# One product with C on GpSimd, and the residual sum in PSUM, in a state-space stage

## The diff under test

The scan of chunk 3 writes its states over its inputs in SBUF instead of over its decays in PSUM. GpSimd, and no longer VectorE, multiplies them with C, in place, between its inputs of chunks 6 and 7, and TensorE sums that chunk from there; GpSimd's inputs of chunk 7, which reuse the buffer, wait for that sum. Besides, the residual sum is written back to the PSUM tile that it reads, and the statistics and the normalisation read it there.

```diff
--- before.py
+++ after.py
@@ -57,6 +57,7 @@
 SCANS = QUADS * HALF
 BC = 2 * STATE
 RING_IN, RING_OUT = 4, 2
+POOL_CHUNK = 3
 
 EXPERTS, TOP, FF = 16, 4, 512
 FT = FF // P
@@ -195,7 +196,6 @@
         yg = carve(HALF, SEQ)
         dbl_s = carve(SEQ)
         reset = carve(SG, 1)
-        y_mam = carve(TPB, D)
         x3 = carve(TPB, D)
         in_wt = carve(2 * INNER)
         tap_w = carve(TAPS, INNER)
@@ -342,6 +342,7 @@
         b_loaded = [sem(f"b_broadcast{j}") for j in range(2)]
         c_loaded = [sem(f"c_broadcast{j}") for j in range(2)]
         dA_done, dBu_done = sem("decay_ready"), sem("input_ready")
+        hp_done = sem("pool_state_times_c")
         scan_done, hc_done, sum_done = sem("scanned"), sem("state_times_c"), sem("states_summed")
         yg_done, out_full = sem("gated_ready"), sem("out_proj_full")
         x3y_done, k_stat, k_var = sem("mamba_residual_done"), sem("mamba_stats"), sem("mamba_var")
@@ -770,9 +771,13 @@
                     if h == 1:
                         ge(pe, x3t_free, b)
                     nc.tensor.matmul(y_ps[h], d_diag[:, h, :], u_s[j][:, h, :], start=True, stop=False)
-                pe.wait_ge(hc_done, SCANS * b + q + 1)
+                if q == POOL_CHUNK:
+                    pe.wait_ge(hp_done, b + 1)
+                else:
+                    pe.wait_ge(hc_done, SCANS * b + q + 1)
+                src = dBu[q % RING_IN] if q == POOL_CHUNK else hc[q % RING_OUT]
                 for s in range(SG):
-                    last = nc.tensor.matmul(y_ps[h], ident, hc[q % RING_OUT][:, s, :], start=False,
+                    last = nc.tensor.matmul(y_ps[h], ident, src[:, s, :], start=False,
                                             stop=quad == QUADS - 1 and s == SG - 1)
                 last.then_inc(sum_done, 1)
 
@@ -1314,13 +1319,17 @@
                 n = SCANS * b + q
                 dve.wait_ge(dA_done, n + 1)
                 dve.wait_ge(dBu_done, n + 1)
-                nc.vector.tensor_tensor_scan(dA_ps[q % 2].rearrange("p s l -> p (s l)"), dA_ps[q % 2].rearrange("p s l -> p (s l)"),
+                dst = dBu[q % RING_IN] if q == POOL_CHUNK else dA_ps[q % 2]
+                nc.vector.tensor_tensor_scan(dst.rearrange("p s l -> p (s l)"), dA_ps[q % 2].rearrange("p s l -> p (s l)"),
                                              dBu[q % RING_IN].rearrange("p s l -> p (s l)"), 0.0,
                                              ALU.mult, ALU.add).then_inc(scan_done, 1)
 
             def times_c(b, j, q):
                 n, quad = SCANS * b + q, q % QUADS
                 dve.wait_ge(scan_done, n + 1)
+                if q == POOL_CHUNK:
+                    dve.sem_inc(hc_done, 1)
+                    return
                 ge(dve, sum_done, n - RING_OUT + 1)
                 if q == 0:
                     dve.wait_ge(c_loaded[j], 8 * b - 8 * j + 16)
@@ -1340,11 +1349,11 @@
             def residual(b):
 
                 dve.wait_ge(out_full, b + 1)
-                nc.vector.scalar_tensor_tensor(y_mam, x_tok[:, bass.ds(TPB * b, TPB), :], 2.0, out_ps,
+                nc.vector.scalar_tensor_tensor(out_ps, x_tok[:, bass.ds(TPB * b, TPB), :], 2.0, out_ps,
                                                ALU.mult, ALU.add).then_inc(x3y_done, 1)
                 dve.wait_ge(x3y_done, b + 1)
                 for i in range(TPB):
-                    nc.vector.bn_stats(stats[:, i, :], y_mam[:, i, :]).then_inc(k_stat, 1)
+                    nc.vector.bn_stats(stats[:, i, :], out_ps[:, i, :]).then_inc(k_stat, 1)
                 wait_apart(dve, k_stat, TPB * (b + 1))
                 for i in range(TPB):
                     nc.vector.bn_aggr(mv[:, i, :], stats[:, i, :]).then_inc(k_var, 1)
@@ -1355,7 +1364,7 @@
                 ge(dve, x3t_full, b)
                 ge(dve, x3_stored, b)
                 for i in range(TPB):
-                    nc.vector.tensor_scalar(x3[:, i, :], y_mam[:, i, :], mv[:, i, 0:1], rstd[:, i:i + 1],
+                    nc.vector.tensor_scalar(x3[:, i, :], out_ps[:, i, :], mv[:, i, 0:1], rstd[:, i:i + 1],
                                             ALU.subtract, ALU.mult).then_inc(x3_done, 1)
 
             def batch(b, j, has_prev, has_next):
@@ -1669,10 +1678,21 @@
                 if q == 0:
                     pool.wait_ge(du_done, b + 1)
                     pool.wait_ge(b_loaded[j], 8 * b - 8 * j + 16)
-                ge(pool, scan_done, n - RING_IN + 1)
+                if q == POOL_CHUNK + RING_IN:
+                    pool.wait_ge(sum_done, n - RING_IN + 1)
+                else:
+                    ge(pool, scan_done, n - RING_IN + 1)
                 nc.gpsimd.tensor_tensor(dBu[q % RING_IN], b_all[j][:, SG * quad:SG * (quad + 1), :],
                                         du_s[:, h, :].unsqueeze(1).to_broadcast([P, SG, SEQ]),
                                         ALU.mult).then_inc(dBu_done, 1)
+
+            def pool_times_c(b, j):
+
+                q = POOL_CHUNK
+                pool.wait_ge(scan_done, SCANS * b + q + 1)
+                pool.wait_ge(c_loaded[j], 8 * b - 8 * j + 16)
+                nc.gpsimd.tensor_tensor(dBu[q % RING_IN], dBu[q % RING_IN], c_all[j][:, SG * q:SG * (q + 1), :],
+                                        ALU.mult).then_inc(hp_done, 1)
 
             def batch(b, j, has_prev, has_next):
                 inputs(b, j, 3)
@@ -1684,6 +1704,7 @@
                 if has_prev:
                     store_x3(b - 1)
                 inputs(b, j, 6)
+                pool_times_c(b, j)
                 if has_next:
                     log_rest(b + 1)
                 inputs(b, j, 7)
```

## The computation

```python
def _selective_scan(u, dt, A, Bm, Cm, D):
    dA = jnp.exp(dt[..., None] * A)
    dBu = (dt * u)[..., None] * Bm[:, :, None, :]
    _, h = jax.lax.associative_scan(combine, (dA, dBu), axis=1)   # h[t] = dA[t] * h[t-1] + dBu[t]
    y = jnp.einsum('blds,bls->bld', h, Cm)                        # sum over 16 states
    return y + u * D

def _mamba(x, ...):                                               # 256 inner channels
    xz = jnp.einsum('bld,ed->ble', x, in_proj_w)
    xin, z = jnp.split(xz, 2, axis=-1)
    xc = jax.nn.silu(_causal_depthwise_conv(xin, conv_w, conv_b))
    dbl = jnp.einsum('bld,ed->ble', xc, x_proj_w)
    dt, Bm, Cm = jnp.split(dbl, [DT_RANK, DT_RANK + D_STATE], axis=-1)
    dt = jax.nn.softplus(jnp.einsum('blr,dr->bld', dt, dt_proj_w) + dt_proj_b)
    y = _selective_scan(xc, dt, -jnp.exp(A_log), Bm, Cm, D)
    return jnp.einsum('bld,ed->ble', y * jax.nn.silu(z), out_proj_w)

x = _layernorm(x + (h + _mamba(h, ...)))   # h = _layernorm(x, gamma, beta), and x is normalised already
```

## Baseline

| what | value |
|---|---|
| median of 3 runs | 3827.35 us (3824.6 to 3827.61) |
| the profiled execution's own time | 3829.38 us |
| its span in the profile | 3827.6 us |
| VectorE busy from 1700 to 2600 us, inside the state-space stage | 872.25 us of 900 |
| GpSimd busy there | 729.13 us |
| TensorE busy there | 707.54 us |
| ScalarE busy there | 664.13 us |

### Profiler output for the unedited kernel

The page is one execution under the profiler, slowest core; times in us unless marked ns, Lnnn a source line. Parts: engine busy times, 40 slices in busy tenths (PEclk is TensorE's granted clock), DMA queues, the critical chain, the costliest instruction groups (busy, mean ns, idle before and its releaser), DMA issues.

```text
span 3827.6 us, 61014 instructions
## 1 busy us (share of the span) xinstructions
PE 2850.2 (74%) x16955; PEld 2056.7 (54%) x17050; DVE 2381.1 (62%) x4816; ACT 1793.2 (47%) x4517; POOL 1600.7 (42%) x1392
## 2 busy tenths in 40 slices
PE   4899898898899999867777777777400039999960
PEld 3666666666454445445555555555300039989860
DVE  2556656666212211369999999999510047777779
ACT  2556656656322222267777777776000015555530
POOL 1111111112000100168878888787067754444431
PEclk8889989999999999989999999999655569999985
DMA  9000000000000000033333333332311112222225
GB/s 277 13 5 5 4 4 5 4 5 2 1 1 0 0 0 0 0 143 133 133 133 133 133 133 133 133 133 89 103 48 53 55 52 63 62 64 62 64 87 170
DMA packets 147998, 252.08 MB, mean 66 GB/s; under 512 B 21055, under 2 KB 117323, under 8 KB 139632
## 3 DMA queue, kind: packets, MB, share of 16 engines
q1 hardware_dynamic: 131056, 216.87, 16.6%
q0 software_dynamic: 16896, 34.64, 2.7%
HBM read 192.66 MB, written 59.83 MB: 66 GB/s over the span
## 4 chain that ended last, share of the span: by engine, by line
DVE 21%; issue 14%; PE 13%; POOL 3%; DVEq 3%; ACT 2%; DMA 0%; POOLq 0%; SPq 0%; ACTq 0%
DVE ps L1317 13%; PE ps L863 5%; PE ps L872 5%; POOL gathered L1748 3%; DVEq L1501 2%; DVE arena L1327 1%; DVE arena L1509 1%; DVE arena L1358 1%; DVE arena L1575 1%; ACT ps L1059 1%; PE ps L784 1%; PE ps L775 1%; PE ps L840 1%; ACT L1050 1%; PE ps L855 0%
## 5 line engine op out<-in xcount | busy, mean ns | idle before, releaser
L775 PE MATMUL ps<-arena,cst 128*128 128x256 f32 x2048 | 533.3, 406 | 202.9 <-DVE arena L1327 202.9
L1673 POOL TENSOR_TENSOR arena<-arena 128x1024 f32<-128x1024 f32 x256 | 597.3, 2355 | 95.3 <-DVE ps L1317 88.0
L1114 ACT ACTIVATE arena<-ps,arena 128x128 f32<-128x128 f32 x1088 | 310.1, 368 | 649.5 <-PE ps L863 649.5
L1317 DVE TENSOR_TENSOR_SCAN ps<-ps,arena 128x1024 f32<-128x1024 f32 x256 | 585.8, 2288 | 8.1 <-POOL arena L1673 6.5
L775 PEld LDWEIGHTS ps<-arena,cst 128*128 128x128 f32 x2048 | 389.0, 199 | 331.6 <-DVE arena L1327 278.7
L686 PE MATMUL ps<-arena 128*128 128x512 f32 x1024 | 444.0, 592 | 0.0
L1059 ACT ACTIVATE ps<-arena 128x255 f32<-128x255 f32 x1024 | 426.1, 462 | 0.8
L1758 POOL DMA_INDIRECT results<-arena x272 | 279.5, 1028 | 310.3 <-DVE arena L1533 186.1
L923 ACT ACTIVATE arena<-ps,arena 128x128 f32<-128x128 f32 (+1 forms) x1024 | 346.9, 430 | 21.2 <-DVE arena L1156 21.2
L855 PE MATMUL ps<-cst,arena 128*128 128x128 f32 x272 | 74.6, 275 | 360.4 <-DMA arena<-gathered 360.4
L1604 POOL TENSOR_TENSOR veps<-mv,eps_c 128x2 f32<-128x2 f32 (+1 forms) x112 | 22.1, 198 | 751.1 <-DVE mv L1286 557.2
(11 more groups left out here) (186 smaller groups left out, 4776.3 us busy)
## 6 DMA issues: line engine op xcount, KB each, us to landing
arena<-bc_rows SPq DMA_DIRECT2D x64, 2048.0 KB, 9.3
gathered<-arena SPq DMA_DIRECT2D x34, 544.0 KB, 7.8
arena<-gathered SPq DMA_DIRECT2D x272, 68.0 KB, 1.8
arena<-results SPq DMA_DIRECT2D x16, 1024.0 KB, 5.3
results<-arena POOLq DMA_INDIRECT x272
arena<-L_attn_x SPq DMA_DIRECT2D x32, 128.0 KB, 2.1
arena<-L_ffn_w SPq DMA_DIRECT2D x1, 4096.0 KB, 14.4
arena<-L_ffn_w SPq DMA_DIRECT2D x16, 256.0 KB, 5.6
```

The lines of the kernel that those rows point to most:

```text
L775: last = nc.tensor.matmul(y_ps[h], ident, hc[q % RING_OUT][:, s, :], start=False, stop=quad == QUADS - 1 and s == SG - 1)
L1114: last_ = nc.scalar.activation(hid[i % 2][:, m, :], h_ps[i % 2][:, m, :], ACT.Gelu, bias=w_t[i][:, 2 * FF + m:2 * FF + m + 1])
L1317: nc.vector.tensor_tensor_scan(dA_ps[q % 2].rearrange("p s l -> p (s l)"), dA_ps[q % 2].rearrange("p s l -> p (s l)"), dBu[q % RING_IN].re ...
L1673: nc.gpsimd.tensor_tensor(dBu[q % RING_IN], b_all[j][:, SG * quad:SG * (quad + 1), :], du_s[:, h, :].unsqueeze(1).to_broadcast([P, SG, SEQ ...
```

## On the chip

Run time went up by 1.4%.

The changed kernel takes 3883.74 us (median of 4 runs, 3880.13 to 3886.21) against 3827.48 us for the kernel before (4 runs). The ratio is 1.0138, with a 95% interval of 1.0120 to 1.0155. The forecast of 3833 us, range 3822 to 3848, missed.

The account below looks back on a forecast made before the run. VectorE set the pace before; afterwards its gating waits for GpSimd's product and TensorE's sum. The gain is lost, 0.1 to 0.2 us is added per sequence, PSUM reads maybe 0.05: 3827 + 6 = 3833 us, range 3822 to 3848.

Parts of the forecast that it names:

- the normalisation gets cheaper in PSUM: VectorE's two normalising instructions, 1.59 us beside GpSimd's products, were to cost some 0.6 us when reading PSUM.
- GpSimd and TensorE stand in the path and eat the gain: Before y is gated: chunk 3's sum ends at 10.85 us, 0.3 us later than before, although VectorE is almost 2 us ahead.
- from the gating to the next scan only a wait would change: Gating to scan of chunk 5: 2.27 us before, of which about 0.15 us was a wait that a later gating absorbs.
- the sum of chunk 3 takes 1.99 us wherever it stands: TensorE's sum after GpSimd's product: counted as 0.06 + 1.99 us, the duration in the kernel before.
- a normalisation that still waits for GpSimd: Normalisation still waits when reading PSUM: scan of chunk 3 ends 1 us later in all 32 sequences, about 3864 us.
- the way to 3811 us: GpSimd's product and TensorE's sum together 0.8 us shorter: gating would follow the scan of chunk 4, about 3811 us.

## Afterwards

### Why the prediction was wrong

**The main cause of the measured outcome.** The scan of a sequence is done in eight chunks, and the change gives the product of chunk 3 with C to GpSimd. That product stands in the path of VectorE, which cannot gate y before TensorE has summed chunk 3, and it pushes two further costs into the path: a small minimum of VectorE's (part of the softplus of the next sequence) now meets work of GpSimd and grows from 0.69 to 1.47 or 2.05 us, and the sum of chunk 3 is often met by TensorE's clock at half. The product, which VectorE would do in 1.22 us, costs 88 us over the kernel: with the residual sum kept in PSUM and all products left to VectorE the kernel took 3795.37 us, and with the product on GpSimd as well it took 3883.74 us. Per sequence of the state-space stage, from the profiled executions:

| step, from one kernel to the next | us per sequence | over 31 sequences |
|---|---|---|
| residual sum in PSUM alone: 32.23 to 31.27 | -0.96 | -30 us |
| GpSimd's product, its hand-over and the sum in the path, with both costs below taken away: 31.27 to 32.35 | +1.08 | +33 us |
| the minimum beside GpSimd's inputs of chunk 7: 32.35 to 33.49 | +1.14 | +35 us |
| TensorE's clock at half in some sums: 33.49 to 34.08 | +0.59 | +18 us |
| together, before rounding: 32.23 to 34.08 | +1.84 | +57 us |

By the medians of all runs the four steps are -32, +25, +40 and +23 us. The split of the last two depends on their order: taken away first, the minimum's cost was 1.04 us per sequence, and the clock's then 0.69. Of the 0.96 us of the first step 0.18 is the clock too: the kernel before had four slow sums of chunk 3, the one with the residual sum alone in PSUM none.

**That the normalisation gets cheaper in PSUM: right.** The two instructions were forecast at 0.6 us instead of 1.59 and took 0.72 us. Reading SBUF, they had overlapped GpSimd's inputs of 2.35 us. Reading PSUM they took 0.72 us while GpSimd ran all the same. The Trainium skill, "SBUF — State Buffer", section "Who interferes with whom", says that a VectorE instruction with at most one SBUF input, outside the 2-port modes, does not contend with GpSimd; the 0.72 us from PSUM agree. Why the same instruction with its source in SBUF was slowed beside GpSimd is not settled by a run here.

**That GpSimd and TensorE stand in the path and eat the gain: right.** The sum was forecast to end 10.85 us after the start of the normalisation; it ended at 10.85 us (2123.75 + 1.99 - 2114.89), and the gating followed after 0.04 us, 10.89 us after that start where it had been 10.63. With the two further costs taken away, the scan of chunk 5 began 13.04 us after the start of the normalisation, where it was 12.90 us before. The forecast had added 0.1 to 0.2 us. VectorE also idled 1.48 us for ScalarE's decays ahead of the scan of chunk 4, which the forecast does not name; the sum ended still later, so that wait cost nothing here.

**That from the gating to the next scan only a wait would change: wrong, and the largest miss.** The prediction carried over the 2.27 us between the gating and the scan of chunk 5, in which a minimum of 0.69 us lies that it did not look at. It took 3.44 us, or 2.86 us behind a slow sum. GpSimd used to be idle when VectorE took the minimum. The product made GpSimd's later work late, and its inputs of chunk 7, 2.35 us long, now ran from 2126.40 to 2128.75 us; the minimum began at 2127.25 and ended 0.55 us after them, having taken 2.05 us. In a sequence with a slow sum they ran until 2196.94 us and the minimum ended at 2197.49, again 0.55 us later. With those inputs moved behind the minimum it took 0.68 us in every sequence but the first, and the kernel 3849.04 us instead of 3883.74. The Trainium skill, in the same section of "SBUF — State Buffer", states that a VectorE instruction with two SBUF inputs contends with a GpSimd instruction that reads SBUF. The minimum is one with two SBUF inputs, and the trace agrees: 0.68 us alone, 1.47 and 2.05 us beside GpSimd. The products and scans of VectorE here have one SBUF and one PSUM input, and stayed at 1.22 and 2.29 us beside GpSimd.

**That the sum of chunk 3 takes 1.99 us wherever it stands: wrong, the second miss.** In 17 of 32 sequences it took 3.4 to 3.8 us, at a granted clock of 0.50 (1.2 GHz) in the windows where it was looked at. TensorE had been idle for at most 1.47 us ahead of this sum before, and for 2.6 to 2.7 us after (1.6 in the last sequence), as it waits for GpSimd. Half clock was there before as well, but mostly where nobody waited: 15 of the 32 sums of chunk 2 took 2.6 to 3.8 us and only four of chunk 3 took 3.2 us or more. With four matmuls with a zero matrix put into that idle time, all of these sums took 2.0 us, and the kernel 3860.83 us. The Trainium skill, "TensorE: Matmul & The Clock Gate", section "Part 1: The HAM clock gate", says that the clock of the array is halved unless activity keeps it up; the granted clock falling to 0.50 after idle time, and not at this sum with the idle time filled, agrees.

**The rival that was named, a normalisation that still waits for GpSimd: it did not happen.** It would have given about 3864 us. VectorE was slowed by GpSimd, but at another instruction than the one that was looked at. Nor did the way to 3811 us come about, for which GpSimd's product and the sum had to be 0.8 us shorter: they took 2.34 us and at least 1.99 us, as forecast.

### What to carry to other kernels

When work goes to another engine, shift that engine's whole later program in the timeline, and look at what its moved instructions now run beside: here 35 us came from a small VectorE instruction with two SBUF inputs that the change did not touch. A product is free on an idle engine only where its consumer does not wait; here, with both further costs taken away, the kernel took 3820.84 us against 3827.12 us before (ratio 1.0007, 0.9984 to 1.0031), so the wait for GpSimd cost about as much as the whole change had saved on VectorE. Try the parts of a change apart: the residual sum in PSUM alone made the kernel faster, 3795.37 us, and the other part hid it.

### What the runs showed of the hardware

- The same VectorE minimum, 128x512 with both inputs in SBUF, took 0.68 us with GpSimd idle and up to 2.05 us when it began during a GpSimd product of 2.35 us; in both sequences shown it ended 0.55 us after that product.
- TensorE's sum of one chunk took 1.99 us at a granted clock of 1.00 and 3.64 us at 0.50. Idle times of the same 2.62 us were followed by either, and so were idle times of 1.56 us ahead of the sum of chunk 2 in the kernel before, so which sum is hit is not to be read from the idle time alone, and it stays open what decides it. The four zero matmuls moved the half clock away from the sum of chunk 3, but with the inputs late as well it still met that of chunk 2 in seven sequences.
- A scan with its output in SBUF took 2.28 us and with its output in PSUM 2.29 us. GpSimd's product of two full operands took 2.34 us, the one with a broadcast operand 2.36 us.
